# Value sums of two attention steps formed side by side in every second step

### What does this kernel compute?

```python
qh = (q @ wq + bq).reshape(b, -1, NH, D).transpose(0, 2, 1, 3)   # 16 heads of 32
kh = (k @ wk + bk).reshape(b, -1, NH, D).transpose(0, 2, 1, 3)   # k = v = ctx, 16 x 2048 x 512
vh = (v @ wv + bv).reshape(b, -1, NH, D).transpose(0, 2, 1, 3)
attn = jnp.einsum('bhqd,bhkd->bhqk', qh, kh) / SCALE
score = jax.nn.softmax(attn, axis=-1)
out = jnp.einsum('bhqk,bhkd->bhqd', score, vh)
out = out.transpose(0, 2, 1, 3).reshape(b, -1, NH * D)
return out @ wo + bo
```

### Which lines change?

In the loop, the value sums of steps s-2 and s-1 are both formed in every even step s (and, for steps 14 and 15, at the end of the batch), into two neighbouring ranges of 128 columns of bank 4; odd steps form none. VectorE takes over two sums with one instruction of 256 columns. The probabilities get four buffers, and an exponential waits for the step four before. In odd steps from 5 on the first projection group goes to bank 4 in place of bank 5. The last batch keeps its two buffers and its order.

```diff
--- before.py
+++ after.py
@@ -736,8 +736,10 @@
 
     NS = NKC * DC
     ADDS = NS - DC
+    TWINS = NS // 2
     LAST = B - 1
     ITEM_BANKS = ((), (5,), (5, 0), (5, 6, 0))
+    ODD_BANKS = (4, 0)
     LAST_BANKS = (5, 6, 0)
 
     def items(s):
@@ -754,14 +756,14 @@
     def placed(s):
 
         todo = items(s)
-        return list(zip(todo, ITEM_BANKS[len(todo)]))
+        return list(zip(todo, ODD_BANKS if s > DC and s % 2 else ITEM_BANKS[len(todo)]))
 
     with ExitStack() as stack:
         sc = Scope(nc, stack, "a")
         k_t = sc.at("x_k", [P, DC, KEYS], F32, 1)
         v_t = sc.at("x_v", [P, KT, D], F32, 33)
         raw = [sc.at(f"x_raw{n}", [P, DC, D], F32, 41 + 8 * n) for n in range(3)]
-        probsT = sc.at("x_probsT", [P, 2, HG, TPC, S], F32, 65)
+        probsT = [sc.at(f"x_probsT{k}", [P, HG, TPC, S], F32, kb) for k, kb in enumerate((65, 73, 183, 191))]
         pairs = sc.at("x_pairs", [P, HG, 2, S], F32, 81)
         total = sc.at("x_total", [P, DC, HG, S], F32, 85)
         part = sc.at("x_part", [P, HG, S], F32, 93)
@@ -817,11 +819,15 @@
         def cols(n, m):
             return slice(n * m, (n + 1) * m)
 
+        def probs(i, s):
+
+            return probsT[s % (2 if i is LAST else 4)]
+
         def add_up(eng, i, s):
 
             eng.wait_ge(exped, START + i * NS + (s + 1))
             eng.wait_ge(summed, START + i * NS + s)
-            eng.tensor_tensor(pairs[:], probsT[:, s % 2, :, 0:2], probsT[:, s % 2, :, 2:4], ALU.add).then_inc(paired, 1)
+            eng.tensor_tensor(pairs[:], probs(i, s)[:, :, 0:2], probs(i, s)[:, :, 2:4], ALU.add).then_inc(paired, 1)
             eng.wait_ge(paired, START + i * NS + (s + 1))
             if s < DC:
                 eng.wait_ge(den_done, START + i)
@@ -922,7 +928,7 @@
 
             def normalise(i):
                 pool.wait_ge(recip_ready, START + (i + 1))
-                pool.wait_ge(gathered, START + (i + 1) * NS)
+                pool.wait_ge(gathered, START + (i + 1) * TWINS)
                 pool.tensor_tensor(recip[:], acc_t[:].rearrange("p g s -> p (g s)"), recip[:],
                                    ALU.mult).then_inc(normed, 1)
 
@@ -976,9 +982,10 @@
 
             def exp(i, s):
                 act.wait_ge(scored, START + i * NS + (s + 1))
-                act.wait_ge(pv_done, START + i * NS + max(s - 1, 0))
-                act.wait_ge(paired, START + i * NS + max(s - 1, 0))
-                act.activation(probsT[:, s % 2].rearrange("p j t s -> p (j t s)"),
+                over = max(s - (1 if i is LAST else 3), 0)
+                act.wait_ge(pv_done, START + i * NS + over)
+                act.wait_ge(paired, START + i * NS + over)
+                act.activation(probs(i, s)[:].rearrange("p j t s -> p (j t s)"),
                                scores.rearrange("p j n -> p (j n)"), ACT.Exp).then_inc(exped, 1)
 
             def copy_shift(n):
@@ -1053,16 +1060,17 @@
                     dve.tensor_reduce(maxima[:, c, g * HG + j:g * HG + j + 1], banks[:, j], AX.X,
                                       ALU.max).then_inc(maxed, 1)
 
-            def gather(i, s):
-                g = s % DC
-                dve.wait_ge(pv_done, START + i * NS + (s + 1))
-                if s == 0:
+            def gather(i, w):
+                g = 2 * w % DC
+                sums, acc = tops[:, 0, 0:2 * S].rearrange("p (g s) -> p g s", g=2), acc_t[:, g:g + 2]
+                dve.wait_ge(pv_done, START + i * NS + 2 * (w + 1))
+                if w == 0:
                     dve.wait_ge(normed, START + i)
-                if s < DC:
-                    dve.tensor_copy(acc_t[:, g], tops[:, 0, 0:S]).then_inc(gathered, 1)
+                if w < DC // 2:
+                    dve.tensor_copy(acc, sums).then_inc(gathered, 1)
                 else:
-                    dve.wait_ge(gathered, START + i * NS + (s - DC + 1))
-                    dve.tensor_tensor(acc_t[:, g], tops[:, 0, 0:S], acc_t[:, g], ALU.add).then_inc(gathered, 1)
+                    dve.wait_ge(gathered, START + i * TWINS + (w - DC // 2 + 1))
+                    dve.tensor_tensor(acc, sums, acc, ALU.add).then_inc(gathered, 1)
 
             def negate(n):
                 dve.wait_ge(maxed, START + HG * n * NS + HG * NS)
@@ -1093,11 +1101,11 @@
                 for s in range(NS):
                     if s >= DC:
                         maximum_by_head(i + 1, s - DC, tops)
-                    if s:
-                        gather(i, s - 1)
+                    if s and s % 2 == 0:
+                        gather(i, s // 2 - 1)
                 maximum_by_head(i + 1, NS - 4, tops)
                 maximum_by_head(i + 1, NS - 3, scores)
-                gather(i, NS - 1)
+                gather(i, TWINS - 1)
                 maximum_by_head(i + 1, NS - 2, scores)
                 maximum_by_head(i + 1, NS - 1, tops)
                 negate(i + 1)
@@ -1198,11 +1206,11 @@
                 pe.wait_ge(exped, START + i * NS + (s + 1))
                 if g == 0:
                     pe.wait_ge(v_ready, START + i * KT + (c + 1) * TPC)
-                here = cols(g, S) if last else slice(0, S)
+                here = cols(g, S) if last else cols(s % 2, S)
                 for t in range(TPC):
                     for j in range(HG):
                         mm = pe.matmul(tops[rows(j), 0, here], v_t[:, c * TPC + t, cols(g * HG + j, DH)],
-                                       probsT[:, s % 2, j, t],
+                                       probs(i, s)[:, j, t],
                                        start=t == 0 and (s == 0 or not last),
                                        stop=t == TPC - 1 and (s == NS - 1 or not last))
                 mm.then_inc(pv_done, 1)
@@ -1227,7 +1235,7 @@
                     before = placed(s - 1) if s else []
                     if s >= DC:
 
-                        pe.wait_ge(gathered, START + i * NS + (s - 1))
+                        pe.wait_ge(gathered, START + i * TWINS + (s - 1) // 2)
                         for it, b in before if s > DC else placed(s - 2):
                             if b >= HG:
                                 await_item(n, *it)
@@ -1244,11 +1252,10 @@
                             await_item(n, *it)
                     score(i, s)
 
-                    if s:
+                    if s and s % 2 == 0:
                         if s >= DC:
                             await_maxed(n, s - DC, 1)
-                        elif s > 1:
-                            pe.wait_ge(gathered, START + i * NS + (s - 1))
+                        weigh(i, s - 2)
                         weigh(i, s - 1)
 
                     for it, b in placed(s):
@@ -1263,7 +1270,7 @@
                         item(n, *it, b)
 
                 before = items(NS - 1)
-                pe.wait_ge(gathered, START + i * NS + (NS - 1))
+                pe.wait_ge(gathered, START + i * TWINS + (TWINS - 1))
                 await_item(n, *before[0])
                 await_maxed(n, NS - 5)
                 top(n, NS - 4, tops)
@@ -1271,6 +1278,7 @@
                 await_item(n, *before[1])
                 top(n, NS - 3, scores)
                 await_maxed(n, NS - 4, 1)
+                weigh(i, NS - 2)
                 weigh(i, NS - 1)
                 await_maxed(n, NS - 4, 2)
                 item(n, "v", NKC - 1, 0, LAST_BANKS[0])
@@ -1278,7 +1286,7 @@
                 item(n, "v", NKC - 1, 1, LAST_BANKS[1])
                 await_maxed(n, NS - 3)
                 top(n, NS - 2, scores)
-                pe.wait_ge(gathered, START + i * NS + NS)
+                pe.wait_ge(gathered, START + i * TWINS + TWINS)
                 await_item(n, "v", NKC - 1, 1)
                 top(n, NS - 1, tops)
                 await_maxed(n, NS - 2, 1)
```

### What did one profiled run look like?

One profiled execution on the slowest core, in us unless ns is written; L12 is line 12 of the kernel. 1 busy time (PEld: TensorE's weight loads), 2 busy tenths in 40 slices (PEclk: granted clock), 3 DMA queues, 4 the chain that ended last, 5 costly groups with the idle time before them and its releaser, 6 DMA issues.

```text
span 3565.3 us, 77801 instructions
## 1 busy us (share of the span) xinstructions
PE 3455.1 (97%) x31956; PEld 2676.7 (75%) x31956; DVE 1773.0 (50%) x3434; ACT 1107.7 (31%) x1264; POOL 2034.6 (57%) x1174
## 2 busy tenths in 40 slices
PE   7999999999999999999999999987999899989999
PEld 5777777777777777777777777766777688878887
DVE  5323233233332333323323333266888588789997
ACT  2233333333333333333333333342111322321111
POOL 2277876868768777787686876813444400023332
PEclk9999999999999999999999999998999999999999
DMA  3211110110111101101011011021112332320000
GB/s 122 74 40 35 36 46 16 55 34 26 45 34 37 34 28 43 39 32 46 16 55 34 28 43 34 25 76 42 57 47 79 126 101 98 123 71 25 18 24 18
DMA packets 83370, 174.62 MB, mean 49 GB/s; under 512 B 7184, under 2 KB 43152, under 8 KB 73872
## 3 DMA queue, kind: packets, MB, share of 16 engines
q1 hardware_dynamic: 82512, 168.14, 14.0%
q10 hardware_dynamic: 576, 2.10, 0.2%
HBM read 136.39 MB, written 33.82 MB: 48 GB/s over the span
## 4 chain that ended last, share of the span: by engine, by line
PE 86%; DVE 8%; issue 2%; POOL 1%; ACT 1%; DMA 1%; SPq 0%; ACTq 0%; DVEq 0%; POOLq 0%
PE a_bank L92 61%; PE a_bank L1178 7%; PE a_bank L1204 7%; PE a_bank L1192 6%; PE a_bank L1187 2%; DVE s_rden L543 1%; ACT x_probsT L981 1%; DVE s_st L104 1%; DVE s_am L515 1%; PE a_bank L2139 1%; POOL s_rstd L412 0%; PE a_bank L1213 0%; DMA m_w_raw<-in_w 0%; POOL m_w L1551 0%; DMA m_ff_src<-in_w_ff 0%
## 5 line engine op out<-in xcount | busy, mean ns | idle before, releaser
L1053 DVE TENSOR_REDUCE x_maxima<-a_bank 128x1 f32<-128x512 f32 x960 | 593.5, 684 | 1230.8 <-PE a_bank L1178 1230.8
L92 PE MATMUL a_bank<-x_wv,x_ctx 128*128 128x512 f32 x3072 | 743.3, 396 | 2.5 <-DVE x_maxima L1047 2.5
L92 PE MATMUL a_bank<-x_ctx,x_wk 128*128 128x512 f32 x3072 | 741.9, 396 | 1.3 <-POOL x_ctx L912 1.3
L824 POOL TENSOR_TENSOR x_pairs<-x_probsT 128x1024 f32<-128x1024 f32 x240 | 573.2, 2388 | 237.9 <-ACT x_probsT L981 233.2
L92 PEld LDWEIGHTS a_bank<-x_wv,x_ctx 128*128 128x128 f32 x3072 | 565.8, 188 | 171.0 <-DVE x_maxima L1053 39.2
L92 PEld LDWEIGHTS a_bank<-x_ctx,x_wk 128*128 128x128 f32 x3072 | 564.8, 188 | 142.6 <-issue 16.4
L981 ACT ACTIVATE x_probsT<-a_bank 128x2048 f32<-128x2048 f32 x256 | 481.7, 1882 | 384.4 <-PE a_bank L1192 259.7
L975 ACT ACTIVATE x_v<-a_bank 128x512 f32<-128x512 f32 x256 | 153.0, 597 | 607.4 <-PE a_bank L92 607.4
L971 ACT ACTIVATE x_k<-a_bank,x_bk 128x512 f32<-128x512 f32 x256 | 176.2, 688 | 478.3 <-PE a_bank L92 478.2
L912 POOL TENSOR_TENSOR x_ctx<-x_ctx_raw,x_ctx 128x2048 fp32r<-128x2048 f32 x64 | 295.4, 4615 | 5.0
L1178 PE MATMUL a_bank<-x_k,x_q_max 32*128 32x512 f32 x2048 | 283.5, 633 | 10.4 <-DVE x_acc L1062 10.4
(11 more groups left out here) (199 smaller groups left out, 3970.3 us busy)
## 6 DMA issues: line engine op xcount, KB each, us to landing
x_ctx_raw<-in_ctx SPq DMA_DIRECT2D x64, 1024.0 KB, 4.9
m_ff_src<-in_w_ff SPq DMA_DIRECT2D x44, 192.0 KB, 2.5
wq_ff<-m_ff_dst SPq DMA_DIRECT2D x44, 192.0 KB, 1.9
m_w_raw<-in_w SPq DMA_DIRECT2D x32, 256.0 KB, 2.8
f_w_in<-wq_ff SPq DMA_DIRECT2D x22, 256.0 KB, 3.3
q_x<-in_x SPq DMA_DIRECT2D x16, 256.0 KB, 4.2
q_all<-q_out SPq DMA_DIRECT2D x16, 256.0 KB, 2.2
x_q_max<-q_all SPq DMA_DIRECT2D x16, 256.0 KB, 5.8
```

The lines of the kernel that those rows point to most:

```text
L92: mm = pe.matmul(out, lhs[a], rhs[b], start=first and n == 0, stop=last and n == 2)
L824: eng.tensor_tensor(pairs[:], probsT[:, s % 2, :, 0:2], probsT[:, s % 2, :, 2:4], ALU.add).then_inc(paired, 1)
L1053: dve.tensor_reduce(maxima[:, c, g * HG + j:g * HG + j + 1], banks[:, j], AX.X, ALU.max).then_inc(maxed, 1)
```

### How fast was the old version?

| | |
|---|---|
| time, median of 3 runs | 3569.13 us (3563.65 to 3569.36) |
| profiled execution, its own time | 3567.13 us |
| its span in the profile | 3565.3 us |
| TensorE matmul busy | 3455.1 us (97%) |
| VectorE busy | 1773.0 us (50%) |
| ScalarE busy | 1107.7 us (31%) |
| GpSimd busy | 2034.6 us (57%) |
| value sums (8192 records) | 276.7 us busy, 276 ns mean |
| exponentials (256) | 481.7 us busy, 1882 ns mean |

### What happened to the run time?

The edit hardly moved the run time (-0.20%).

The kernel took 3559.12 us, median of 15 runs (3556.05 to 3562.33), against 3567.20 us of 15 runs of the kernel before (3562.90 to 3569.36): ratio 0.9980, 95% interval 0.9972 to 0.9988. The profiled execution has a span of 3556.7 us.

The account below looks back on a forecast made before the run. The prediction took TensorE to bound the batch loop. From 3569 us it took 20 us for saved switches of shape and added 10 us lost at step 4: 3559 us, range 3550 to 3574.

Parts of the forecast that it names:

- The mechanism of the prediction: Batch loop on TensorE: two value sums in a row pay the switch of shape once; step 4 loses some time.
- first term: Value sums in the batch loop: 120 pairs each save one turnover of 0.17 us, 20 us saved.
- The second term: Step 4 of each batch: 0.37 us won, a 1.01 us sum moved behind; 0.64 us a batch, 10 us lost.
- the 0.25 us put between the exponential's end and the shift product: Step 4: signalling estimated at some 0.25 us, part of about 2.6 us from scores 3's end to scores 4 proper.
- The step-4 loss: Step 4 of each batch: sum of step 2 no longer fills the exponential's wait; 0.64 us a batch, 10 us.
- What the prediction left out of the path: Other waits have slack in odd steps; VectorE's fewer gathers and the looser buffers lie off the path.
- The strongest counter-case: Value-sum pairs: second sum also takes 1.01 us, step 4 loss of 0.64 to 1.0 us a batch stands alone; about 3581 us.

### Why was the prediction right?

**The main cause: one switch of shape less for every two steps.** The change takes no matmul away, and TensorE bounds the loop in which it acts (2082 of 2092 us busy before, the rest one wait of 0.69 us a batch). The trace shows value sums as matmuls of 128x32, scores before them as 32x128, projections behind them as 128x128. A sum that stands alone holds TensorE for 1.01 us; two in a row hold it for 1.88 us, not 2.02. That is 0.138 us in each of 8 pairs of 15 batches: 17 us. With three projection matmuls put between the two sums of each pair, and nothing else undone, the kernel took 3603.81 us, 45 us more than with the change: the sums took 1.01 us each again (0.14 us a pair), and the projection that was cut in two took 5.89 us instead of 5.67 (0.22 us a pair). The second part of the projection shows no wait in the trace; what it pays is the switch. That the shape counts, and not the mere change to another group, is seen where neighbours share a shape: scores followed by the maximum product, both 32x128 but with other operands and banks, hold TensorE for 0.89 us, scores followed by a value sum for 0.99. The Trainium skill, page "TensorEngine Tiling (Array Packing)", section "Key Properties", says that changing the tiling mode drains TensorE; the trace agrees as far as it goes, with 0.14 us lost by a stretch of value sums and 0.22 us by a stretch of projections, though a drain itself is not seen in it.

**The mechanism of the prediction held; its first term was too large.** It read 0.17 us of turnover from a single sum (1.01 us less 32 starts at 0.026 us, which makes 0.18) and gave all of it to the pair: 20 us. Measured were 0.14 us, 17 us. The step that was off is the mean distance of 0.026 us. The starts of a value sum come in fours, 0.007 us apart within a four and 0.109 us from one four to the next (0.133 once, after the first four). A sum has 8 fours, so 8 x 0.109 = 0.87 us and not 0.83 are its regular pace, and 0.14 us are left for the switches at its ends. The joint of two sums is free, as the prediction took it to be. How many records (x) of the pair at 1093.73 us had started by the end of each window, 0.11 us later each time, shows it:

```profile
core 0: us, PE busy (x), PEclk, DMA share, GB/s
1093.72:1094.39 0.67, 0.66 (x24) 1.00 0.00 0
1093.72:1094.50 0.78, 0.77 (x28) 1.00 0.00 0
1093.72:1094.61 0.89, 0.88 (x32) 1.00 0.00 0
1093.72:1094.72 1.00, 0.99 (x36) 1.00 0.00 0
1093.72:1094.83 1.11, 1.10 (x40) 1.00 0.00 0
```

The first sum has 32 records, and the next four, of the second sum, come at the same pace as the rest.

**The second term was too large as well, by about as much.** Step 4 of a batch is where TensorE waits for the exponential of step 3. The prediction expected that the sum of step 2, until then formed while TensorE waited for the exponential, would be paid in full later, and that 0.64 us a batch would be lost, 10 us in all. Measured: the time from scores 3 to scores 4 fell from 3.96 to 3.40 us, a gain of 0.56 and not of 0.37, so 1.01 - 0.56 = 0.45 us a batch were lost, 7 us. The step that was off is the 0.25 us put between the exponential's end and the shift product that opens scores 4, a term for which the prediction gave no row. Measured are 0.05 us, in all 15 batches: the exponential ended at 1070.16 + 1.88 = 1072.04, the product started at 1072.09. The sum of both terms as measured, 15 x (8 x 0.14 - 0.45) = 10 us, is what the loop lost (9.7 us). That the forecast of 3559 us met 3559.12 so closely is luck: the two terms were too large by some 3 us each and cancel, and the sum started from 3569 us, a median of three runs, where 15 runs gave 3567.20. By these medians the whole gain is 8.1 us; the interval of the ratio, 4 to 10 us, holds the 9.7 of the loop too.

**The step-4 loss is real, and the wait beside it is not its size.** With the sums of steps 2 and 3 formed one at a time again, the loop took 5.3 us less than with the change (3552.36 us in all, 0.9958 of the kernel before against 0.9980). TensorE's new wait in step 4, 1.14 us a batch or 17 us in all, would have promised three times that: most of it is time that TensorE used to fill with a sum and a wait of 0.69 us for VectorE's copy.

**What the prediction left out of the path was off it.** The four buffers and the later wait of the exponential, put alone into the kernel before, gave 3568.89 us, ratio 1.0003 (0.9993 to 1.0012). With the halved gathers kept and the pairs broken the kernel took 3603.81 us, so the gathers are not the gain either. In odd steps nothing new waited: two steady steps, from one maximum product to the next but one, took 1118.87 - 1101.28 = 17.59 us where they had taken 1123.48 - 1105.75 = 17.73, the difference being the pair alone. The move of a projection group to bank 4 in odd steps was not run by itself; the two terms above account for the loop without it.

**The strongest counter-case** had the second sum of a pair cost the full 1.01 us, and about 3581 us. It did not occur; the pair's 1.88 us rule it out.

### What carries over to other kernels?

On an engine that is busy all the time, count the switches between shapes of matmul in the order of work, and put groups of one shape side by side. Here a stretch of one shape lost 0.14 or 0.22 us to its switches, which no busy share and no list of waits shows, and only the distance from start to start does. Read that distance matmul by matmul: a mean hides that starts come in groups. Before moving work, look whether it was filling a wait: what fills a wait is cheap where it stands and is paid where it goes (here 0.45 of 1.01 us were lost by moving a sum out of one). Read the waits of a loop in a window that ends with it: here the stretch to 2400 us took in 40 us of the last batch before the change, and with them 12.0 of the 21.7 us of waits that it lists. A new wait in the profile is not the cost of the change: compare the distance between two fixed points of the order before and after.

### What did the runs show of the hardware that was not expected?

At a granted clock of 1.00, a switch costs on both sides: 24 projection matmuls of 128x128 cut by a value sum of 128x32 took 5.89 us instead of 5.67, beside the 0.14 us that the sum itself pays. Between the end of an exponential on ScalarE and the start of the matmul that waited for it lay 0.05 us, when the matmul's group was next in line. Two value sums of the same shape joined without loss, though a semaphore wait that was already met stood between them and the second read and wrote elsewhere: 0.109 us from the last four starts of the first to the first four of the second, as within a sum.
